# A two-tile recommendation kernel: shorter filler between the row gathers, and tile 0's weighted sum moved from VectorE's row chain to ScalarE and one reduction

**Profiler page.** How to read it: one execution, slowest core, us unless ns; L and a number is a source line. 1 busy time by engine, 2 the same in 40 slices (tenths; PEclk the granted TensorE clock), 3 DMA queues, 4 the chain that set the end, 5 groups by cost and what they waited for, 6 DMA issues and landing times.

```text
span 260.6 us, 2136 instructions; the slowest of 8 cores (259.2 to 260.6 us)
## 1 busy us (share of the span) xinstructions
PE 217.2 (83%) x705; PEld 99.4 (38%) x707; DVE 150.6 (58%) x238; ACT 50.1 (19%) x94; POOL 221.8 (85%) x320
## 2 busy tenths in 40 slices
PE   0019999999999896999898988989897978988584
PEld 0014444353443433343434443434434332343461
DVE  2669565746547371746363645586996535286452
ACT  1020111101121110111010111151013112153433
POOL 3998888888888888888888888888888888888850
PEclk9999999999999999999999999999999997799898
DMA  6981112411331115111611111011111111111120
GB/s 107 261 295 33 24 23 55 130 20 23 89 94 20 23 28 158 20 20 20 167 23 20 20 21 25 20 20 20 25 23 21 20 20 23 22 25 20 20 20 0
DMA packets 7539, 13.16 MB, mean 51 GB/s; under 512 B 2812, under 2 KB 2952, under 8 KB 7528
## 3 DMA queue, kind: packets, MB, share of 16 engines
q0 software_dynamic: 5056, 5.19, 11.1%
q1 hardware_dynamic: 2472, 7.85, 10.4%
HBM read 13.02 MB, written 0.00 MB: 50 GB/s over the span
## 4 chain that ended last, share of the span: by engine, by line
POOL 81%; issue 10%; PE 4%; DMA 2%; ACT 1%; DVE 0%
POOL hist L357 54%; POOL idle L356 25%; POOL items L357 2%; DMA raw<-index 1%; DMA hist<-table,idx 1%; PE turned L555 1%; PE ffn L475 0%; PE grown L590 0%; PE pre L414 0%; PE mid L419 0%; ACT late_rows L641 0%; PE pre L412 0%; DVE low L884 0%; ACT x L611 0%; PE turned L406 0%
## 5 line engine op out<-in xcount | busy, mean ns | idle before, releaser
L357 POOL DMA_INDIRECT hist<-table,idx x148 | 141.4, 955 | 24.4 <-issue 24.4
L387 PE MATMUL grown<-hot,staged 128*128 128x512 f32 x196 | 95.5, 610 | 2.6 <-issue 2.6
L751 DVE TENSOR_SCALAR hot<-rel 128x1536 f32<-128x1536 f32 x49 | 85.2, 1744 | 4.8 <-PE ffn L387 4.8
L356 POOL MEMSET idle<- 128x384 uint8 x158 | 69.4, 439 | 3.6 <-DVE idx L731 3.5
L387 PEld LDWEIGHTS grown<-hot,staged 128*128 128x128 f32 x196 | 35.2, 193 | 40.8 <-issue 40.7
L387 PE MATMUL ffn<-hot,staged 128*128 128x512 f32 x98 | 50.0, 592 | 0.0
L804 DVE TENSOR_TENSOR prod_t<-turned,item_t 128x512 f32<-128x512 f32 (+1 forms) x20 | 13.3, 663 | 54.8 <-ACT hist_t L616 53.3
L387 PEld LDWEIGHTS ffn<-hot,staged 128*128 128x128 f32 x98 | 18.8, 192 | 24.0 <-issue 24.0
L619 ACT ACTIVATE hidden<-pre,half_b 80x512 f32<-80x512 f32 (+1 forms) x20 | 13.2, 662 | 75.8 <-DVE pre L810 75.0
L810 DVE TENSOR_TENSOR pre<-pre,item_part 80x512 f32<-80x512 f32 (+1 forms) x20 | 13.4, 669 | 24.8 <-PE pre L414 24.3
L406 PE MATMUL turned<-packed,hist 128*128 128x128 f32 x72 | 11.9, 285 | 16.2 <-DMA hist<-table,idx 16.1
(11 more groups left out here) (160 smaller groups left out, 102.4 us busy)
## 6 DMA issues: line engine op xcount, KB each, us to landing
staged<-table SPq DMA_DIRECT2D x14, 448.0 KB, 3.6
hist<-table,idx POOLq DMA_INDIRECT x148, 2.4
key_raw<-key_index SPq DMA_DIRECT2D x1, 768.0 KB, 7.2
packed<-weights SPq DMA_DIRECT2D x1, 481.0 KB, 13.6
raw<-index SPq DMA_DIRECT2D x1, 127.5 KB, 2.5
sparse_rows<-sparse_table,idx POOLq DMA_INDIRECT x6
items<-table,idx POOLq DMA_INDIRECT x4
y<-dense_t SPq DMA_DIRECT2D x2, 1.0 KB
```

The costliest lines, as they stand in the source:

```text
L356: nc.gpsimd.memset(idle[:, next(turn_of), :], 0)
L357: gp.indirect_dma_start(rows, None, source, bass.IndirectOffsetOnAxis(ap=column, axis=0)).then_inc(landed, 16)
L387: last = nc.tensor.matmul(grown_of[u][:, 0:GROWN_COLS], staged[piece % STAGED][:, n, at, :], hot[:, c % HOTS, u, 0:GROWN_COLS], start=(c = ...
L751: nc.vector.tensor_scalar(hot[:, c % HOTS, :, 0:GROWN_COLS], rel_in, float(c), None, ALU.is_equal).then_inc(hot_ready, 1)
```

**Starting point.**

| | before |
|---|---|
| median of 3 runs, us | 263.32 (262.18 to 263.44) |
| the profiled execution: its time, its span, us | 262.44, 260.6 |
| spans of the eight cores, us | 259.2 to 260.6 |
| busy share of the span: TensorE / VectorE / ScalarE / GpSimd | 83% / 58% / 19% / 85% |
| the chain that ended last, by engine | GpSimd 81%, issue 10%, TensorE 4%, DMA 2%, ScalarE 1% |
| of that chain, by line | gathers of `hist` (L357) 54%, filler (L356) 25% |
| mean granted TensorE clock, 0 to 200 us | 1.00 |
| the same in 200-220, 220-230, 230-240, 240-250 us | 0.91, 0.83, 1.00, 0.83 |

**Reference program.**

```python
mask = seq_inputs[:, :, 0] != 0                       # L = 40 history steps
other_info = concat([dense_inputs] + [emb_sparse[i][sparse_inputs[:, i]] for i in range(3)])
seq_embed  = concat([emb_seq[i][seq_inputs[:, :, i]] for i in range(2)])   # [B, 40, 128]
item_embed = concat([emb_seq[i][item_inputs[:, i]] for i in range(2)])     # [B, 128]
q = broadcast(item_embed)
info = concat([q, seq_embed, q - seq_embed, q * seq_embed])
h = sigmoid(info @ att_W1 + att_b1)                   # 80
h = sigmoid(h @ att_W2 + att_b2)                      # 40
logits = where(mask, (h @ att_Wf + att_bf)[..., 0], NEG_INF)
att = softmax(logits)
user_info = einsum('bl,bld->bd', att, seq_embed)
x = batch_norm(concat([user_info, item_embed, other_info]))
x = prelu(x @ ffn_W1 + ffn_b1); x = prelu(x @ ffn_W2 + ffn_b2)
return sigmoid(x @ out_W + out_b)
```

**Modification.** The filler is 320 bytes instead of 384, and the first gather has none in front of it. Tile 0's 40 rows are multiplied by their weights in place by ScalarE, ten rows after the second tanh of each of steps 11 to 14; VectorE then adds them up with one reduction over 40 x 128 elements in step 15 (`add_tile_0`), after it has added the item's part to the built rows and before the product of step 16. The chain of VectorE row sums, its joining, and their semaphores are gone for tile 0. The logits signal VectorE at four steps instead of twenty. Each table piece is loaded by one DMA that covers both tables instead of two.

```diff
--- before.py
+++ after.py
@@ -79,7 +79,7 @@
     EARLY_CHUNKS, PER_STEP = 4, 3
     MIXED_STEP = [i for i, st in enumerate(STEPS) if st[0:2] == (1, s.MIXED[0])][0]
     GATHERED = TILES * NX - UNITS * GROWN_SIZE
-    PAUSE = 384
+    PAUSE = 320
     GROWN_STEP = -(-(CHUNKS - EARLY_CHUNKS) // PER_STEP)
 
     EARLY_TURN = GROWN_STEP + 2
@@ -87,6 +87,10 @@
 
     PART_A, PART_B, LATE = (0, 24, GROWN_STEP + 1), (24, 36, COUNT - 2), (36, L)
     LATE_SIZE = LATE[1] - LATE[0]
+
+    LOGITS_OF_PARTS = (FIRST_1 - 1, PART_A[2] - 1, PART_B[2] - 1, COUNT - 1)
+
+    SUM_STEPS, SUM_ROWS = 4, L // 4
 
     EXTRA = (32, 36)
     EXTRA_SIZE = EXTRA[1] - EXTRA[0]
@@ -246,7 +250,7 @@
         items_landed = sem("items_landed")
         step_landed = [sem(f"step{i}_landed") for i in range(COUNT)]
         sparse_landed = [sem(f"sparse_landed{t}") for t in range(TILES)]
-        unit_landed = [[sem(f"unit_landed{k}_{n}") for n in range(NB)] for k in range(STAGED)]
+        piece_landed = [sem(f"piece_landed{k}") for k in range(STAGED)]
         key_step = sem("key_step")
         pairs_ready = sem("pairs_ready")
         rel_ready = sem("rel_ready")
@@ -291,6 +295,7 @@
         max_ready = sem("max_ready")
         weights_ready = sem("weights_ready")
         sum_step = sem("sum_step")
+        rows_weighed = sem("rows_weighed")
         part_ready = sem("part_ready")
         diagonal_ready = sem("diagonal_ready")
         extra_row_ready = sem("extra_row_ready")
@@ -319,28 +324,26 @@
 
             pairs = table.rearrange("n (p c r) e -> p n c (r e)", p=P, r=2)
 
-            def load_unit(u):
-                piece, n = divmod(u, NB)
+            def load_piece(piece):
                 k = piece % STAGED
                 if piece >= STAGED:
 
                     sp.wait_ge(hot_used, (piece - STAGED + 1) * PER_PIECE)
-                sp.dma_start(staged[k][:, n, :, :], pairs[:, n, piece * PER_PIECE:(piece + 1) * PER_PIECE, :]).then_inc(unit_landed[k][n], 16)
+                sp.dma_start(staged[k][:, :, :, :], pairs[:, :, piece * PER_PIECE:(piece + 1) * PER_PIECE, :]).then_inc(piece_landed[k], 16)
 
 
             sp.dma_start(raw[:, :, :], index).then_inc(index_loaded, 16)
             sp.dma_start(key_raw[:, :], key_index.broadcast_to([P, KEYS])).then_inc(keys_loaded, 16)
-            for u in range(NB):
-                load_unit(u)
+            load_piece(0)
             sp.dma_start(packed[:, :], weights).then_inc(weights_loaded, 16)
-            for u in range(NB, STAGED * NB):
-                load_unit(u)
+            for piece in range(1, STAGED):
+                load_piece(piece)
 
             sp.dma_start(dense_raw[E:E + ND, :], dense_t[0:ND, :]).then_inc(network_loaded, 16)
             for tile, row in ((x[3], BIAS_ROW), (y1, H1), (y2, H2)):
                 sp.dma_start(tile[row:row + 1, :], dense_t[ND:ND + 1, :]).then_inc(network_loaded, 16)
-            for u in range(STAGED * NB, PIECES * NB):
-                load_unit(u)
+            for piece in range(STAGED, PIECES):
+                load_piece(piece)
             sp.wait_ge(score_ready, TILES)
             sp.dma_start(out.rearrange("r o -> o r"), score[:, :]).then_inc(stored, 16)
             sp.wait_ge(stored, 16)
@@ -353,7 +356,9 @@
 
             def gather(rows, source, column, landed):
 
-                nc.gpsimd.memset(idle[:, next(turn_of), :], 0)
+                turn = next(turn_of)
+                if turn > 0:
+                    nc.gpsimd.memset(idle[:, turn, :], 0)
                 gp.indirect_dma_start(rows, None, source, bass.IndirectOffsetOnAxis(ap=column, axis=0)).then_inc(landed, 16)
 
 
@@ -380,8 +385,7 @@
 
                 piece, at = divmod(c, PER_PIECE)
                 if at == 0:
-                    for n in range(NB):
-                        pe.wait_ge(unit_landed[piece % STAGED][n], 16 * (piece // STAGED + 1))
+                    pe.wait_ge(piece_landed[piece % STAGED], 16 * (piece // STAGED + 1))
                 pe.wait_ge(hot_ready, c + 1)
                 for u, n in enumerate(UNIT_TABLES):
                     last = nc.tensor.matmul(grown_of[u][:, 0:GROWN_COLS], staged[piece % STAGED][:, n, at, :],
@@ -433,7 +437,9 @@
             def logits_of(i):
                 t, first, size = STEPS[i]
                 pe.wait_ge(hidden2_ready, i + 1)
-                last_layer(t, first, size, hidden2).then_inc(logits_done, 1)
+                last = last_layer(t, first, size, hidden2)
+                if i in LOGITS_OF_PARTS:
+                    last.then_inc(logits_done, 1)
 
 
             def grown_fold():
@@ -637,6 +643,14 @@
                 nc.scalar.activation(weight[:, t, first:end], logit[:, t, first:end], ACT.Exp, bias=neg_max[:, k:k + 1],
                                      accum_out=total[:, k:k + 1]).then_inc(weights_ready, 1)
 
+            def weigh_in_place(rows):
+
+                act.wait_ge(weights_ready, 1)
+                for l in rows:
+                    row = hist[:, 0, l * D:(l + 1) * D]
+                    last = nc.scalar.activation(row, row, ACT.Copy, scale=weight[:, 0, l:l + 1])
+                last.then_inc(rows_weighed, 1)
+
             def weighed_row(to, l, by, ready):
                 nc.scalar.activation(to, hist[:, 1, l * D:(l + 1) * D], ACT.Copy, scale=by).then_inc(ready, 1)
 
@@ -680,6 +694,8 @@
                 if EARLY_TURN <= i < COUNT - 1:
                     copy_step(i + 1)
                 tanh2(i)
+                if FIRST_1 < i <= FIRST_1 + SUM_STEPS:
+                    weigh_in_place(range((i - FIRST_1 - 1) * SUM_ROWS, (i - FIRST_1) * SUM_ROWS))
                 if i == GROWN_STEP + 2:
                     copy_user(0)
                 if i == COUNT - 2:
@@ -840,6 +856,12 @@
                 sums_done[0] += 1
                 chain[side] = sums_done[0]
 
+            def add_tile_0():
+
+                dve.wait_ge(rows_weighed, SUM_STEPS)
+                nc.vector.tensor_reduce(part_sum[:, 0, :], hist[:, 0, :].rearrange("p (l d) -> p d l", d=D), AX.X,
+                                        ALU.add).then_inc(part_ready, 1)
+
             def add_rows(k, t, first, rows):
 
                 bank = sums[:, (k // 2) * 2 * D:(k // 2 + 1) * 2 * D]
@@ -893,20 +915,17 @@
                 split_by_sign(ffn2_done, t, ffn2_out(t), low2[:, cols], low2_ready, y2[0:H2, cols], y2_ready)
 
 
-            SUM_STEPS = GROWN_STEP - 1 - FIRST_1
-            SUM_ROWS = L // SUM_STEPS
-
             dve.wait_ge(items_copied, 1)
             for i in range(COUNT):
                 if i == FIRST_1:
-                    maximum(0, 0, 0, L, i)
+                    maximum(0, 0, 0, L, 1)
                 product(i)
                 if i == PART_B[2]:
 
                     dve.wait_ge(grown_logits_done, 1)
-                    maximum(2, 1, PART_B[0], PART_B[1], i)
+                    maximum(2, 1, PART_B[0], PART_B[1], 3)
                 if i == PART_A[2]:
-                    maximum(1, 1, PART_A[0], PART_A[1], i)
+                    maximum(1, 1, PART_A[0], PART_A[1], 2)
 
                 ahead = grown_in(i + 1)
                 for c in ahead[0:-2]:
@@ -935,10 +954,9 @@
                     dve.wait_ge(weights_ready, 1)
                     nc.vector.reciprocal(inv_total[:, 0:1], total[:, 0:1]).then_inc(sum_step, 1)
                     sums_done[0] += 1
-                if FIRST_1 < i <= FIRST_1 + SUM_STEPS:
-                    add_rows(0, 0, 0, range((i - FIRST_1 - 1) * SUM_ROWS, (i - FIRST_1) * SUM_ROWS))
-                if i == FIRST_1 + SUM_STEPS:
-                    join_sums(0)
+                if i == GROWN_STEP:
+                    add_tile_0()
+                    dve.wait_ge(sum_step, 1)
                     diagonal(0)
                 if i == PART_A[2]:
                     dve.wait_ge(weights_ready, 2)
@@ -962,7 +980,7 @@
 
 
 
-            dve.wait_ge(logits_done, COUNT)
+            dve.wait_ge(logits_done, len(LOGITS_OF_PARTS))
             softmax_settled(nc.vector.copy_predicated(late_logit[:, 2:2 + LATE_SIZE], kept[:, 1, LATE[0]:LATE[1]], logits[:, 1, LATE[0]:LATE[1]]))
             nc.vector.tensor_reduce(neg_late[:, :], late_logit[:, :], AX.X, ALU.max, negate=True).then_inc(max_ready, 1)
             sparse_features(0, 2)
```

**Estimate beforehand.** The prediction took GpSimd's string of gathers to bound the kernel. It summed -10.5 and -0.6 us (filler) and +2.4 (later products) to -8.7, gave back 0.4 for TensorE's clock, and forecast 255.0 us, range 251.0 to 262.5.

**Effect.** The edit cost 5.1% of the run time.

| | before | after |
|---|---|---|
| median, us | 263.03 (262.18 to 263.44, 4 runs) | 276.37 (274.76 to 283.75, 4 runs) |
| ratio to before | | 1.051, 95% interval 1.044 to 1.059 |
| profiled execution: time, span, us | 262.44, 260.6 | 274.76, 273.0 |
| spans of the cores, us | 259.2 to 260.6 | seven at 254.9 to 259.0, core 5 at 273.0 |

A forecast was written before the change was run, and what follows sets the result against it.

The forecast's parts named there:

- The filler's 64 bytes save 67 ns a round, 10.5 us: GpSimd's 158 gather rounds: the filler loses a sixth of its bytes, saving 67 ns a round, 10.5 us.
- The gathers go on setting the pace up to step 15: A step of eight gathers gets 0.54 us shorter, within TensorE's 1.11 us of waiting before step 15's turn.
- The rival: a shorter filler only makes each gather longer: GpSimd's round stays at 1.55 us, later products are all that is left: 265.5 us; chance of slower 0.17.
- The reduction takes 5.5 us: VectorE, before step 16's product: 5,120 elements take some 5.5 us, scaled from 1,744 ns for 1,536.
- Of the later products 2.4 us remain on the path, and the clock takes 0.4: Of 5.3 us, step 19 absorbs 2.91 and 2.4 remain; TensorE's low clock around step 16 costs 0.4.
- ScalarE's row products fit its idle time: ScalarE's ten row products in a step, some 0.31 us each, fit its idle time.
- The DMAs of the pieces change nothing: The DMAs of the table pieces, and the signals, change nothing on the path.

**Why the prediction was wrong.**

The forecast was 255.0 us, faster. The kernel took 276.4 us, 1.051 times as long as before.

**The step that failed.** The prediction let the gathers set the pace up to step 15 and added up one core's path: 10.5 and 0.6 us off for the filler, 2.4 us on for the reduction. What closer gathers do to the other engines' signals stood in that sum at nothing, without a reason. On the core that set the time it was 16 us.

**The main cause.** The gathers started 1.495 us apart instead of 1.55, and at that spacing TensorE's signals to ScalarE and VectorE came late, by up to 5.6 us a step on one of the eight cores (and by under 2 us on a second one in three steps). Lateness here is the time from the end of TensorE's transposes of a step to the start of the copy that waits for them alone. That core ended at 273.0 us while the other seven ended at 254.9 to 259.0. It isn't any other part of the change: the shorter filler alone in the kernel before made one core late (273.8 us, the seven others at 250.6 to 255.9). The 384-byte filler put back into the changed kernel took the lateness away on all cores and gave 267.7 us. With tile 0's sum put back on VectorE's row chains, or with two DMAs per piece, and all else as changed, one core was still late (264.9 and 269.9 us). These four ran on one chip, where before showed no such core. The dose bears it out: with 384 and 352 bytes no core was late, with 320 bytes one (two in the changed kernel, one of them slightly), with 256 bytes three, and two of those three took 377 and 382 us. The runs with 352 and 256 bytes shared another chip; no run with 320 bytes is on record for it.

**The second cause** is the reduction, on every core. With the 384-byte filler, and all else as changed, the kernel is 1.8% slower than before (1.015 to 1.021).

Now the steps of the prediction.

- *The filler's 64 bytes save 67 ns a round, 10.5 us.* Mis-sized: the filler went from 439 to 385 ns, 54 ns, and 157 of these are 8.5 us. The first gather starts 0.5 us sooner, for which 0.6 was forecast. On core 2 the last gather of the history starts at 233.0 us instead of 241.4.
- *The gathers go on setting the pace up to step 15.* Right on the undisturbed cores: the turn (the transposes) of step 15 still waited 0.63 us for rows on core 1. Wrong on the core that set the time: there it waited for no rows and came at 215.31 us, 9.4 us behind core 1's.
- *The rival: a shorter filler only makes each gather longer.* It did not happen. The gather stayed at 950 ns in the median with every filler. I looked for the price of a shorter filler in GpSimd's own instruction, and it was paid in another engine's signals.
- *The reduction takes 5.5 us.* Mis-sized: 8.76 us, 1.71 ns for each of 5,120 elements. I had scaled 1.14 ns from an operation that reads its elements one after the other, which gives 5.8 us and not 5.5, and this one reads them 512 bytes apart. That the distance is what costs was not measured by itself. The Trainium skill, in "VectorE: DVE Perf Modes", section "Rules for kernel authors", calls `tensor_reduce` the slowest operation of VectorE and expects its 1x mode; that it is slow, the trace agrees.
- *Of the later products 2.4 us remain on the path, and the clock takes 0.4.* Mis-sized, as it follows from the step above. The turn of step 17 came 26.1 us behind that of step 15, against 18.7 before (core 1, 205.96 to 232.10 and 211.56 to 230.27 us). TensorE waited 6.93 us for the product, and its granted clock was 0.50 from 225 to 232 us. The low clock cost some 2.1 us and not 0.4: from the matmul behind the product to the turn of step 17 TensorE took 6.9 us, and before 5.6 with 0.8 of waiting for rows in it. The undisturbed cores ended at 255 to 259 us, and at 250.9 to 253.3 with tile 0's sum put back on the row chains. So the reduction gave back about 6 us of the 9 that the filler gains.
- *ScalarE's row products fit its idle time.* Nearly: they make the copy of step 12 1.8 us late, behind the table loads, and TensorE has a chunk of the built rows to work on meanwhile.
- *The DMAs of the pieces change nothing.* Right: with two DMAs per piece again the cores ended at 256.0 to 258.1 us and the late one at 269.9.
- *All eight cores behave alike.* This was never written down, and it failed. The metric is the slowest of eight, and the late core lost 16 us to the others: 9.4 us up to the turn of step 15 and another 6.7 us up to that of step 16.

**What stays open** is what holds the signals up, and why on this core. It was core 5 in the changed kernel's own runs (their chip isn't on record), core 1 in the three kernels with the 320-byte filler that shared one chip (in two single executions core 3 stood out too), and cores 5, 6 and 7 with the shortest filler on another. It isn't the rows, whose packets arrive as before. It isn't that TensorE has no pauses: core 0 of the changed kernel ran from 36 to 172 us without a gap of half a microsecond, and its copies were on time but for the table loads of step 12. It isn't a general slowness of the core, as ScalarE's signals to VectorE and VectorE's to ScalarE stayed at 0.0 us. What it goes with is the gathers: it comes while they run and ends with them.

It also goes with records missing from the traces. The Trainium skill, in "DMA: Bandwidth & Descriptors", section "Why a DMA increments its semaphore by 16 and not by 1", says that each of the 16 DMA engines posts an increment of its own for a gather. That fits the records: a core with complete ones shows 3,590 semaphore updates before, 2,818 of them from DMAs, and 158 gathers of 16 are 2,528. The trace of a core with much lateness holds about half of them or less (1,606 of 3,425 in the changed kernel, 1,557 to 1,741 of up to 3,590 in the others), though a core can lack some hundreds and not be late (2,808 held on one with the 352-byte filler). In each run it is the four cores of one die that lack records, and every late core is one of those four; but before, and with the 384-byte filler put back, four cores lacked some and none was late. On the late core of the changed kernel the records thin out from 40 us on (44 from DMAs between 60 and 80 us, against 234 on core 1), and the first late signal comes at 89 us. "NOTIFIC — the notification-queue block", a page of the Trainium skill too, says in section 7.1 that the internal pipeline of the block that writes such records always pushes back on what feeds it rather than lose a record inside. No run here shows that block at work. That the lateness comes from it is a guess. The spans and clocks of every execution here come from the profiler, and a run without its records was not made, so it is open whether the shorter filler would cost anything without them.

**What to carry to other kernels.**

A filler that looks like waste on the longest string of the chain can be what keeps the other engines' signals on time, as it was in these traced executions; shorten it in small steps (352 bytes alone gained 1.6%, 320 with the rest of the change lost 5.1%, 256 alone cost 124 us), and look at all cores each time, since the first sign was one core out of eight. A late signal showed here as a wait on "remote" or "issue" whose real producer had finished: compare the end of the producer with the start of the consumer over the steps, on a good core and on the bad one. Before moving work from a slack stretch to a serial one, price it by the same operation on the same access pattern: forty row additions of 0.35 us in VectorE's slack cost nothing that showed, and one reduction of 8.76 us between two steps cost about 6.

**What the runs showed of the hardware.**

- Gathers of 128 rows were issued 1.55, 1.52, 1.495 and 1.44 us apart with the same 0.95 us each, and TensorE's signals were late on none, none, one (in one kernel two) and three cores of eight. The lateness of one signal reached 5.6 us at 1.495 (7.4 with the filler alone) and 23.7 us at 1.44. The three experiments at 1.495 us shared one chip and those at 1.52 and 1.44 another; at 1.55 no core stood out on either.
- The late signal is a late increment: on the late core the turn's semaphore was recorded as incremented 5.56 us after the transposes' end in step 13, and 0.01 us after it on core 1, while the engine that waited started 0.02 to 0.03 us behind the increment on both.
- GpSimd's memset of 256, 320, 352 and 384 bytes in each partition took 325, 378, 405 and 432 ns in the median.
- VectorE's reduction over 40 elements that lie 512 bytes apart took 1.71 ns per element read, against 1.14 for a float32 operation on consecutive ones in the same kernel.
